# An fp32 attention block on one core: who requests the key pool, where the query scales are made, and when the last weights are requested

## The edit

- The 32 loads of the key pool leave SP's queue for POOL's. POOL issues two behind each transposed key unit of the first half (when ACT has copied the unit), one behind each of the second half, and the last 8 (quarter 2, the key tables) together, later.
- The query scales are made behind the keys. ACT takes their square root after the second value copy; DVE runs the six `q_norm` steps one after the other when the last key unit is finished; POOL makes its 16 copies behind its requests for the first queries and keys and ahead of the last 8 pool loads. The four scratch arrays move from `k_pool` into `by_cos` and `by_sin`.
- ACT takes the root of key unit 0 right behind the squares of unit 0, before the squares of unit 1.
- SP requests the last weight block behind the store of the sixth key unit.

```diff
-        q_root = k_pool[:, quarter:quarter + NQ]
...
+        q_root, q_mean = by_cos[:, 0:NQ], by_cos[:, NQ:2 * NQ]
+        q_inv, q_step = by_sin[:, 0:NQ], by_sin[:, NQ:2 * NQ]
...
             def k_block(cb):
-                next_w(9 + cb)
                 if cb == 0:
-                    for k in range(2):
-                        sp.wait_ge(q_store_free[k], 16 + 16 * HK * NT // 2)
-                    sp.wait_ge(q_sums_done, QN + 2)
-                else:
-                    sp.wait_ge(q_scale_done, SEQ * G)
+                    next_w(9)
                 for u in range(UN):
...
                     sp.dma_start(dst, src).then_inc(store_free[u % 2], 16)
-                    if cb == 0:
-                        for k in range(2):
-                            load_pool(u // 4 * 3, u % 4 * 2 + k, POOL_PIECES)
-                    elif 1 <= u <= 4:
-                        for k in range(2):
-                            load_pool(1, 2 * u - 2 + k, POOL_PIECES)
+                    if cb == 0 and u == 5:
+                        next_w(10)
...
                 store_v(u, 1, UN + u + 1)
-                if u < 4:
-                    for k in range(2):
-                        load_pool(2, 2 * u + k, POOL_PIECES)
             for k in range(2):
+                sp.wait_ge(q_store_free[k], 16 + 16 * HK * NT // 2)
...
-            pool.wait_ge(q_inv_done, 1)
...
+            for k in range(2):
+                pool.wait_ge(q_store_free[k], 16 + 16 * HK * NT // 2)
+            pool.wait_ge(q_sums_done, QN + 2)
+            for r in range(RU):
+                pool.wait_ge(turned_done, r + 3)
+                if r < UN:
+                    for k in range(2):
+                        load_pool(r // 4 * 3, r % 4 * 2 + k, POOL_PIECES)
+                else:
+                    load_pool(1, r - UN, POOL_PIECES)
...
             c["load_q"](pool, 1, 1)
+            pool.wait_ge(q_inv_done, 1)
...
+            for g in range(G):
+                for q in range(SEQ):
+                    pool.tensor_copy(scale4[q * S:(q + 1) * S, g, :, :], inv4[g * S:(g + 1) * S, q, :, :]).then_inc(q_scale_done, 1)
+
+            pool.wait_ge(rotated, RU + 1)
+            for k in range(POOL_PIECES):
+                load_pool(2, k, POOL_PIECES)
+            pool.wait_ge(q_scale_done, SEQ * G)
             pool.wait_ge(c["pool_loaded"], 16 * 4 * POOL_PIECES)
             c["gather_k"](pool, 0, 0)
...
-                    if r == 0:
-                        act.wait_ge(q_rotated, QM + 2)
-                        act.activation(q_root, q_sums, ACT.Sqrt, bias=eps[:, 0:1], scale=1.0 / D).then_inc(q_root_done, 1)
...
             for u in range(2):
                 squares_of(u, HK, u)
-            for u in range(2):
                 root_of(0, u)
...
                 v_copy(VU + RU + u, u, VU + RU // 2 + u // 2 * 2)
+                if u == 1:
+                    act.wait_ge(rotated, RU + 1)
+                    act.activation(q_root, q_sums, ACT.Sqrt, bias=eps[:, 0:1], scale=1.0 / D).then_inc(q_root_done, 1)
...
                     if 1 <= u <= KC:
                         split(10 + cb, cb, u - 1)
-                    if cb == 0 and 2 <= u:
-                        q_norm(u - 2)
+            for k in range(UN - 2):
+                q_norm(k)
```

More of the change, by code:

```diff
@@ L188, in stage1 @@
         q_sums = sums[:, 0:HK, :].rearrange("p h n -> p (h n)")
-        q_root = k_pool[:, quarter:quarter + NQ]
-        q_mean = k_pool[:, quarter + NQ:quarter + 2 * NQ]
-        q_inv = k_pool[:, quarter + 2 * NQ:quarter + 3 * NQ]
-        q_step = k_pool[:, quarter + 3 * NQ:quarter + 4 * NQ]
+        q_root, q_mean = by_cos[:, 0:NQ], by_cos[:, NQ:2 * NQ]
+        q_inv, q_step = by_sin[:, 0:NQ], by_sin[:, NQ:2 * NQ]
         @block.sync
@@ L227, in _ @@
             load_x(3)
[L229 to L234, removed]
             def next_w(blk):
@@ L320, in _, with load_pool @@
                                          sums_rows.rearrange("p (b s) -> p b s", s=S)[:, :, 0]).then_inc(q_sums_kept, 1)
-            pool.wait_ge(q_inv_done, 1)
[L323 to L327, removed]
+            def load_pool(part, piece, pieces):
+                size = quarter // pieces
+                first = part * quarter + piece * size
+                cols = slice(first, first + size)
+                pool.dma_start(k_pool[:, cols], a["kpool"][:, cols]).then_inc(c["pool_loaded"], 16)
+            for k in range(2):
[8 more added lines that the diff above has]
+                    load_pool(1, r - UN, POOL_PIECES)
             pool.wait_ge(turn_done, RU + 2)
@@ L335, in _ @@
             c["load_q"](pool, 1, 1)
+            pool.wait_ge(q_inv_done, 1)
+            inv4 = q_inv.rearrange("p (e h b) -> p h e b", e=2, h=SEQ)
+            scale4 = c["q_scale"][:, :, :].rearrange("p b (e g) -> p g e b", g=G)
+            for g in range(G):
[5 more added lines that the diff above has]
+            pool.wait_ge(q_scale_done, SEQ * G)
             pool.wait_ge(c["pool_loaded"], 16 * 4 * POOL_PIECES)
```

## The computation

```
q = rmsnorm(x @ Wq.T) ; k = rmsnorm(x @ Wk.T) ; v = x @ Wv.T     # 32, 8 and 8 heads of 128
q, k = rope(q, pos), rope(k, pos)                                # pos = cache length + token
k_all = concat(k_cache[block_table], k) ; v_all = likewise        # 16 pages of 32 cached keys each
o = softmax(mask(q @ k_all.T / sqrt(128))) @ v_all
```

## Where the time went without the edit

| | us |
|---|---|
| time, median of 3 runs (lowest to highest) | 3061.29 (3060.76 to 3063.66) |
| profiled execution, its own time | 3071.46 |
| span of the profiled execution | 3069.9 |
| PE busy in the span | 3027.6 (99%) |
| DVE, ACT, POOL busy | 1860.2 (61%), 1543.4 (50%), 595.0 (19%) |

### Its profile

One profiled execution on the slowest core, in us unless ns is written; L12 is line 12 of the kernel. 1 busy time (PEld: TensorE's weight loads), 2 busy tenths in 40 slices (PEclk: granted clock), 3 DMA queues, 4 the chain that ended last, 5 costly groups with the idle time before them and its releaser, 6 DMA issues.

```text
span 3069.9 us, 91713 instructions
## 1 busy us (share of the span) xinstructions
PE 3027.6 (99%) x36256; PEld 2351.8 (77%) x36256; DVE 1860.2 (61%) x3587; ACT 1543.4 (50%) x2949; POOL 595.0 (19%) x1430
## 2 busy tenths in 40 slices
PE   8999998999999999999999999999999999999999
PEld 7777777767777777777777888888888888888887
DVE  6777768477888877888886444442333333544445
ACT  6666655377777777777776222221333333322221
POOL 0000001055455455455452000000000000200000
PEclk9999999999999999999999999999999999999999
DMA  5333334566676676676677344412333333743311
GB/s 167 97 110 105 115 110 131 166 208 205 211 220 204 206 219 206 210 220 205 209 219 229 110 126 125 124 65 100 104 103 104 97 110 100 240 148 110 109 41 55
DMA packets 508661, 456.02 MB, mean 149 GB/s; under 512 B 33985, under 2 KB 470593, under 8 KB 503746
## 3 DMA queue, kind: packets, MB, share of 16 engines
q1 hardware_dynamic: 475010, 362.80, 39.3%
q0 software_dynamic: 33344, 88.46, 8.9%
HBM read 321.03 MB, written 130.02 MB: 147 GB/s over the span
## 4 chain that ended last, share of the span: by engine, by line
PE 78%; DMA 1%; issue 0%; DVE 0%; ACT 0%; DVEq 0%; SPq 0%
PE ps_o L1009 18%; PE ps_scores L993 16%; PE s_ps L58 8%; PE s_ps L60 8%; PE s_ps L59 8%; PE s_ps_proj L58 5%; PE s_ps_proj L59 5%; PE s_ps_proj L60 5%; PE s_ps_o L1542 1%; PE s_ps_scores L1518 1%; PE yv_ps L60 1%; PE yv_ps L59 1%; PE yv_ps L58 1%; PE s_ps L1717 0%; PE s_ps L1708 0%
## 5 line engine op out<-in xcount | busy, mean ns | idle before, releaser
L1009 PEld LDWEIGHTS ps_o<-weights_t,v_all 32*128 32x128 f32 x17408 | 514.0, 187 | 111.1 <-issue 110.3
L1009 PE MATMUL ps_o<-weights_t,v_all 32*128 32x128 f32 x17408 | 564.4, 277 | 5.6 <-issue 3.7
L993 PE MATMUL ps_scores<-k_slot,q_slot 128*32 128x288 f32 (+1 forms) x8192 | 525.9, 397 | 7.0 <-PEq L98 4.8
L898 ACT ACTIVATE probs<-masked,shift 128x544 f32<-128x544 f32 x512 | 382.9, 748 | 248.1 <-DVE shift L944 246.6
L944 DVE CUSTOM_DVE_ANT_0 masked<-ps_scores,reach,scale_now 128x544 f32<-128x544 f32 x512 | 390.2, 762 | 179.2 <-PE ps_scores L993 175.0
L993 PEld LDWEIGHTS ps_scores<-k_slot,q_slot 128*32 128x32 f32 x8192 | 241.2, 110 | 201.6 <-issue 9.6
L957 DVE STREAM_TRANSPOSE weights_t<-probs 128x544 f32<-128x544 f32 x512 | 376.8, 736 | 23.5 <-ACT probs L903 10.3
L903 ACT ACTIVATE probs<-probs,inv 128x544 f32<-128x544 f32 x512 | 375.7, 734 | 0.0
L1101 ACT ACTIVATE s_h_hi<-s_h_raw 128x2048 fp32r<-128x2048 f32 x64 | 122.8, 1919 | 488.2 <-PE s_ps L60 472.3
L84 POOL COPY k_slot<-k_pool 128x256 f32 x1024 | 359.3, 410 | 34.8 <-DMA k_pool<-kpool_in 19.1
L58 PE MATMUL s_ps_proj<-y_hi,s_w_hi 128*128 128x512 f32 x640 | 253.1, 395 | 0.0
(11 more groups left out here) (201 smaller groups left out, 4723.0 us busy)
## 6 DMA issues: line engine op xcount, KB each, us to landing
v_all<-vpool_in SPq DMA_DIRECT2D x1024, 128.0 KB, 3.0
qT_scratch<-k_pool SPq DMA_DIRECT2D x32, 1024.0 KB, 5.1
q_slot<-qT_scratch POOLq DMA_DIRECT2D x64, 512.0 KB, 3.5
oT_scratch<-o_t POOLq DMA_DIRECT2D x128, 256.0 KB, 5.1
s_h_raw<-oT_scratch SPq DMA_DIRECT2D x32, 1024.0 KB, 5.8
aT_scratch<-s_o_t SPq DMA_DIRECT2D x32, 1024.0 KB, 5.7
s_h_raw<-aT_scratch SPq DMA_DIRECT2D x32, 1024.0 KB
w_raw<-w_in SPq DMA_DIRECT2D x11, 1024.0 KB, 8.0
```

Source lines behind the costliest of these rows:

```text
L898: act.activation(probs[:, k % BUF, :], masked[:, k % 2, :], ACT.Exp, bias=shift[:, k % BUF:k % BUF + 1], scale=-1.0, accum_out=total[:, k ...
L993: m = pe.matmul(ps_scores[q * S:(q + 1) * S, k % 2, cols], q_slots[j][:, head, r * S:(r + 1) * S], k_slots[j][:, pages, head * PSIZE:(head ...
L1009: m = pe.matmul(ps_o[:, q, 0:GS], v_all[rows, j, t, e * D:(e + 1) * D], weights_t[rows, g, :, t * S:(t + 1) * S], start=t == 0, stop=t == NPP)
```

## Measured

The edit saved 0.5% of the run time.

| | before, us | after, us |
|---|---|---|
| time, median of 5 runs (lowest to highest) | 3061.29 (3060.76 to 3063.66) | 3046.34 (3044.65 to 3051.72) |
| profiled execution, its own time | 3071.46 | 3051.72 |
| its span | 3069.9 | 3050.2 |
| first transposes of the keys | 465.26 | 462.88 |
| last transposes of the keys, S | 575.87 | 559.10 |

The ratio is 0.995 with a 95% interval of 0.9939 to 0.9961: faster by 14.95 us between the medians, 11.9 to 18.7 by the interval. 3044.5 was forecast.

The account below looks back on a forecast made before the run. PE, working in 99% of the span, was taken as the bound, losing time in the key stage to idle and slow clock. 5.8 + 5.4 + 6.1 - 0.5 = 16.8 us off 3061.3 gave 3044.5, range 3042 to 3050.5.

Parts of the forecast that it names:

- Root of unit 0: First key units: an earlier root removes PE's idle before the first transposes and the long first step, gaining 5.8 us.
- q_norm: Fourth key unit: without the reciprocal on DVE, PE's wait and the half-speed step behind it go, gaining 5.4 us.
- Last weights: Key units: an earlier request ends ACT's wait and PE's 12.40 us step, gaining 6.1 us.
- DVE at its limit: Key units carrying a weight quarter: DVE takes 6.45 us against PE's 6.34, costing 0.5 us (0 to 1.5).
- Pool loads on POOL: Key units: POOL issues 24 loads that nobody waits for before the end; cost 0, no gain.
- End of the block: After the last key unit: SP's chain still ends last, about two microseconds after POOL's; charge 0, at worst 3 us.
- Rival 1: Block's end: POOL's chain ends last, about 3 us past SP's; 3045.5 to 3050, say 3048 us; chance 0.17.
- Rival 2: Key units: one of the three gaps stays or comes back, worth 5.4 to 6.1 us; 3050.3 us; chance 0.12.
- Rival 3: Block's end: POOL's 8 late loads starve, 3.5 us each, making the kernel slower at 3066 us; chance 0.04.
- Rival 4: Key units: nothing moves, since something else ending at the same moment sets the gaps; 3061 us; chance 0.04.

Follow-up runs that it names:

- loads_on_sp: The changed kernel with all 32 pool loads on SP's queue again, behind the same stores as before the change; median 3044.99 us, ratio 0.9952.
- the repeat: The changed kernel run once more with no edit; median 3046.41 us, ratio 0.9944 against the kernel before.
- weights_alone: The kernel before with only the request for the last weights moved behind the sixth key store; median 3056.53 us, ratio 0.9988.
- late_on_sp: The changed kernel with only the last 8 pool loads on SP, behind the first four value stores; 3044.84 us, one run.
- norm_back: The changed kernel with ACT's root, DVE's six q_norm steps and POOL's copies back among the key units; median 3050.10 us, ratio 0.9967.
- paced: The changed kernel with first value copy before last key unit, late loads before scale copies, query and key requests after them; median 3045.26 us, ratio 0.9942.
- root_back: The changed kernel with both roots again behind the squares of both key units; median 3054.09 us, ratio 0.9975.
- copies_twice: The changed kernel with POOL's 16 query scale copies made twice; median 3054.55 us, ratio 0.998.

## Looking back

### Why the prediction was right

- **Root of unit 0**, forecast 5.8: the first mark 2.38 earlier and the first step 10.08 - 6.37 = 3.71 shorter, 6.1, or 5.9 without what stood ahead of the change. Put in alone it gave 5.9, taken out it cost 6.4. Right.
- **`q_norm`**, forecast 5.4: the three steps from the second mark to the fifth took 24.43 in the earlier trace rows and take 6.53 + 6.44 + 6.46 = 19.43: 5.0 net of DVE's own lateness in these steps. Taken out, 5.1. Right; the forecast had that lateness as a term of its own.
- **Last weights**, forecast 6.1: 12.40 - 6.57 = 5.8; alone 5.9. Right, and the earlier place is enough for it. The loads that stood ahead of the request, which the prediction also named, matter only when the request stays late: there their absence saves 1.8 us.
- **DVE at its limit**, forecast 0.5: the fifteen steps exceed 15 x 6.34 by 1.1, and the steps with a weight quarter take 6.42 to 6.57. The last five steps of before already had 0.3 of that (32.01 us from 543.86 to 575.87), so the change added 0.8, inside the term's bounds.
- **Pool loads on POOL**, forecast 0: the queue changes no step of PE (`loads_on_sp`).
- **End of the block**, forecast 0, with SP last: S to scores is 41.18 against 41.25, so the size was right, but the step was wrong: POOL is last. That it cost nothing was luck, as four terms of POOL's chain were off and nearly cancelled. The chain began 2.0 us earlier (copies at S + 14.1, forecast 16.1), as the second value copy could run at S + 6.0 instead of 7.8. The scale copies took 7.65 us instead of 9.37, which had been called an upper value. From the last issue (584.4) to the gather it took 7.0 us instead of 4.2: 5.9 to land and 1.0 more until the first copy. And behind the gather the chain lacked a term, the DRAIN's tail of 3.0. So the gather ended at S + 37.8 (forecast 39.0) and the DRAIN at S + 40.8, SP's at S + 40.5. Rival 1 took place, at a price of some 0.3 us at most instead of 3.
- **Rival 2** did not; no gap stayed or came back. **Rival 3** did not: the eight loads took 4.25 us together, 0.53 each. **Rival 4** is excluded by the edits of one gap at a time.

The terms as measured, 6.1 + 5.0 + 5.8, less 0.15 in the other steps, make the 16.77 by which S is earlier. The gain of the medians, 14.95, is 1.9 less than the 16.84 of the marks, and the same in the repeat (3061.22 - 3046.41 = 14.8). Both lie within the intervals, and the repeat's ratio, 0.9944, would be 17.1 us. Whether something is given back behind the first scores or the one profiled execution of before was late at its marks (by 0.15 it was, and the first mark of `weights_alone`, ahead of its edit, was 0.6 off) is open; the spread of 10 us behind the scores hides it.

### What to carry to other kernels

Count the gaps against the undisturbed step of the bounding engine: three gaps with 2 to 4 us of idle each were worth 17 together, since the step behind each also held matmuls at half speed. When work is moved to a queue with time to spare, follow that engine to the barrier and count what comes behind its last instruction; to learn its spare time, double a piece of its chain whose length is known. And before taking one wait off the bounding engine, look at what its next wait hangs on: here the first value copy's 2.15 us came back until the requests beside the value stores were moved too.

### What the runs showed of the hardware

**POOL's DRAIN ended later the more DMAs POOL had issued in the block.** Its end lies behind the end of POOL's last copy by 0.28 us with 3 of them (`loads_on_sp`), 2.27 with 27 (`late_on_sp`) and 2.97 with 35 (after), some 0.084 us for each. The nine kernels here with 35 have 2.90 to 2.97, the four with 3 have 0.27 to 0.36. The kernel before, with 3, has 0.35 (600.9 + 3.171, the gather's end at 603.72):

```profile
L98 POOLq DRAIN  x1: 3171/3171/3171, 600.9 to 600.9; - x1
```

With 35 the distance is the same 2.97 in `norm_back`, where the last load went out 11.0 us ahead of the gather instead of 6.4, and 2.96 in `paced`, where three DMAs were issued right ahead of the gather; so it doesn't hang on when they went out. What the engine does in that time no row says; that three counts lie on a line is all that is shown, and the bytes, which grow with the count here, are not told apart from it.

**The same idle time isn't always followed by the same clock.** After 2.15 us of idle on PE before the values the granted clock stayed at 1.00 (2.4 GHz) in the changed kernel. In `root_back`, with the same code there, it was 0.87 from 570 to 580, a mean of full speed and half (1.2 GHz), and the scores came at S + 42.55 instead of 41.18. In `copies_twice` it was 0.84 from 565 to 570 behind the same 2.15 us.
